# Two cross attentions of a perceiver: scores contracted over 32 rows per head group, half pairs of scores interleaved with the weighing, one transpose per batch

## The diff under test

- `qbd` has J = 4 blocks instead of 16: in it each head sits on its own group's 32 rows. One GpSimd instruction makes it for a whole tile (512 elements per partition instead of 4 x 512).
- A score matmul takes the 32 rows of its group (`quarter[g]`) instead of 128. The scores are issued in two pairs; between the two TensorE weighs the values of batch n-2 (before: of batch n-1, after all four scores), with the two `spread` matmuls now behind that weighing.
- VectorE: maxima of the first pair of batch n, then the reciprocal and one transpose (128x1024) of batch n-1, then the maxima of the second pair. `update` of a tile moves one tile later.
- The keys and values of two batches are evicted by one ScalarE instruction over two banks (`pj` is one tile) instead of two.
- `VB` is spread by two ScalarE and two GpSimd instructions per half tile instead of three and one.
- The weights' columns and rows are permuted on the host accordingly.

```diff
+KB = 256 // 32
-ACT_QUADS, POOL_QUADS = (0, 1, 2), (3,)
...
-        self.VB = [sb(f"vb{n}", [P, BT * 256 // 32, J, G, DH]) for n in range(2)]
+        self.VB = [sb(f"vb{n}", [P, BT * KB, G, J, DH]) for n in range(2)]
...
-        qbd = [sb(f"qbd{n}", [P, BT, J * G, S]) for n in range(2)]
+        qbd = [sb(f"qbd{n}", [P, BT, J, S]) for n in range(2)]
...
-        pj = [ps(f"pj{n}", [P, 512]) for n in range(2)]
+        pj = ps("pj", [P, 2, 512])
...
+        def block_of(p, m, j):
+            r, c = quarter[j], slice(2 * m * KB, 2 * (m + 1) * KB)
+            return (VB[p][r, c, :, j, :].rearrange("p k g d -> p (k g) d"),
+                    VS[r, c, :].rearrange("p k (g d) -> p (k g) d", g=G))
...
         @block.gpsimd
+            def spread_values(t, p, m):
+                wait(pool, s["pv_done"], 4 * (t - 2) + 2 * m + 2)
+                pool.wait_ge(s["v_turned"], 2 * t + m + 1)
+                for j in (2, 3):
+                    block, values = block_of(p, m, j)
+                    nc.gpsimd.tensor_tensor(block, values, zero[quarter[j], :]...,
                                             ALU.add).then_inc(s["v_pool"], 1)
+                    pool.wait_ge(s["v_pool"], 2 * (2 * t + m) + j - 1)
+            def queries(t, p):
                 wait(pool, s["pair_scored"], 8 * (t - 1))
                 nc.gpsimd.tensor_tensor(
-                    qbd[p][:, b, :, :],
-                    QT[:, ds(P * t + S * b, S)].unsqueeze(1).broadcast_to([P, J * G, S]),
-                    con["qmask"].unsqueeze(2).broadcast_to([P, J * G, S]), ALU.mult).then_inc(s["qbd_ready"], 1)
+                    qbd[p][:, :, :, :],
+                    QT[:, ds(P * t, P)].rearrange("p (b q) -> p b q", b=BT).unsqueeze(2).broadcast_to([P, BT, J, S]),
+                    con["qmask"].unsqueeze(1).unsqueeze(3).broadcast_to([P, BT, J, S]),
+                    ALU.mult).then_inc(s["qbd_ready"], 1)
...
+                    if b == 0 and not last:
+                        if first:
+                            pool.wait_ge(s["q_ready"], 4)
+                        queries(t + 1, 1 - p)
+                    if b == 0 and splits:
+                        split_high(nc, pool, s, B, t + 2, p)
+                    if b == 1 and splits:
                         pool.wait_ge(s["spread_ready"], 2 * n + 2)
+                        split_low(nc, pool, s, B, t + 2, p)
+                        pool.wait_ge(s["ctx_split"], 2 * t + 6)
+                    if b >= 2 and not last:
                         pool.wait_ge(s["spread_ready"], 2 * n + 2)
+                        spread_values(t + 1, 1 - p, b - 2)
...
         @block.scalar
-                for c in (2 * h, 2 * h + 1):
-                    act.wait_ge(s["k_mm"], 4 * t + c + 1)
-                    nc.scalar.activation(KT[p][:, c, :], pj[c % 2][:, 0:KVP], ACT.Identity,
-                                         bias=bias[:, 1:2] if biased else 0.0).then_inc(s["k_ready"], 1)
+                act.wait_ge(s["k_mm"], 2 * t + m + 1)
+                nc.scalar.activation(KT[p][:, 2 * m:2 * m + 2, :], pj[:, :, 0:KVP], ACT.Identity,
+                                     bias=bias[:, 1:2] if biased else 0.0).then_inc(s["k_ready"], 1)
...
                     if not last:
                         (key_copies if b % 2 else value_copies)(t + 1, 1 - p, b // 2)
                     if b >= 2 and not last:
-                        spread_values(t + 1, 1 - p, 0, quadrants)
+                        spread_values(t + 1, 1 - p, 0, b - 2)
                     if b < 2 and not first:
-                        spread_values(t, p, 1, quadrants)
+                        spread_values(t, p, 1, b)
...
         @block.vector
+            def turn(n, q):
+                dve.wait_ge(s["exp_done"], 4 * n + 4)
+                wait(dve, s["pv_done"], n - 1)
+                nc.vector.transpose(probsT[q][:, :, :], probs[q][:, :, 0:256]).then_inc(s["p_transposed"], 1)
+            def inverse(n, q):
+                dve.wait_ge(s["exp_done"], 4 * n + 4)
                 wait(dve, s["spread_ready"], 2 * (n - 1))
                 nc.vector.reciprocal(rsum[q][:, :], sums[q][:, :]).then_inc(s["rsum_ready"], 1)
             def tile(t, p, first, last):
                 for b in range(BT):
                     n = 4 * t + b
                     maximum(n, b % 2, 0)
+                    if not begins:
+                        inverse(n - 1, 1 - b % 2)
+                        turn(n - 1, 1 - b % 2)
                     maximum(n, b % 2, 1)
-                    turn(n, b % 2, 0)
-                    if b == 1 and not first:
+                    if b == 3 and not first:
                         finish(t - 1, 1 - p)
-                    if b == 2 and not first:
-                        update(t - 1, 1 - p)
-                    if b == 0 and not (isinstance(t, int) and t < 2):
+                    if b == 0 and not early(t, 2):
+                        update(t - 2, p)
+                    if b == 2 and not early(t, 2):
+                        dve.wait_ge(s["x_updated"], t - 1)
                         norms.take(nc, X, t - 2)
+                    if b in (1, 3) and not last:
+                        values(t + 1, b // 2)
...
         @block.tensor
+            def score(t, p, b, h):
...
+                wait(pe, s["exp_done"], 4 * (n - 1) + 2 * h + 2)
+                for g in (2 * h, 2 * h + 1):
+                    last = nc.tensor.matmul(sc[h][:, g % 2, 0:KV], qbd[p][quarter[g], b, :, :], KT[p][quarter[g], b, 0:KV],
                                             start=True, stop=True)
+                last.then_inc(s["pair_scored"], 1)
...
             def tile(t, p, first, last):
                 for b in range(BT):
-                    score(t, p, b)
+                    score(t, p, b, 0)
+                    if b == 0 and not early(t, 2):
+                        output(t - 2, p)
                     if b >= 2:
-                        spread_rows(t, p, b - 2)
+                        weigh(t, p, b - 2)
                     elif not first:
-                        spread_rows(t - 1, 1 - p, b + 2)
-                    if b == 2 and not first:
-                        output(t - 1, 1 - p)
-                    if b > 0:
-                        weigh(t, p, b - 1)
-                    elif not first:
-                        weigh(t - 1, 1 - p, 3)
+                        weigh(t - 1, 1 - p, b + 2)
+                    score(t, p, b, 1)
                     if not last:
                         project(t + 1, 1 - p, b // 2, 1 - b % 2)
...
-    qmask = np.zeros((P, J * G), f32)
-    qmask[r, G * (r // DH % J) + r // (J * DH)] = 1
+    qmask = np.zeros((P, J), f32)
+    qmask[r, r // DH % J] = 1
```

More of the change, by code:

```diff
@@ L196, in split_high @@
     pool.wait_ge(s["ctx_loaded"], 32 * t + 32)
-    wait(pool, s["k_mm"], 4 * (t - 1))
+    wait(pool, s["k_mm"], 2 * (t - 1))
     nc.gpsimd.tensor_tensor(B.ctx_hl[p][:, :, :], B.ctx_raw[:, :, :],
@@ L255, in cross_attention @@
         QT = sb("qt", [P, T * P])
-        qbd = [sb(f"qbd{n}", [P, BT, J * G, S]) for n in range(2)]
+        qbd = [sb(f"qbd{n}", [P, BT, J, S]) for n in range(2)]
         KT = [sb(f"kt{n}", [P, BT, KVP]) for n in range(2)]
         VT = sb("vt", [P, BT, 256])
-        VS = sb("vs", [P, BT * KB, J * DH])
+        VS = sb("vs", [P, BT * KB, G * DH])
         v256 = [sb(f"v256{n}", [P, BT]) for n in range(2)]
[L261 to L266, removed]
+        probs = [sb(f"probs{n}", [P, G, KV]) for n in range(2)]
+        probsT = [sb(f"probsT{n}", [P, G, 256]) for n in range(2)]
+        nmax = [sb(f"nmax{n}", [P, G]) for n in range(2)]
+        sums = [sb(f"sums{n}", [P, G]) for n in range(2)]
+        rsum = [sb(f"rsum{n}", [P, G]) for n in range(2)]
+        spread = [sb(f"spread{n}", [P, 2, G, J * DH]) for n in range(2)]
         cc = sb("cc", [P, 3, P])
@@ L273, in cross_attention @@
         block = mem.enter_context(nc.Block())
+        quarter = [slice(32 * k, 32 * k + 32) for k in range(4)]
+        q_banks = [sc[0][:, 0, :], sc[0][:, 1, :], sc[1][:, 0, :], sc[1][:, 1, :]]
         def tiles(eng, tile):
@@ L283, in tiles @@
             tile(T - 1, 1, False, True)
+        early = lambda t, n: isinstance(t, int) and t < n
+        def block_of(p, m, j):
+            r, c = quarter[j], slice(2 * m * KB, 2 * (m + 1) * KB)
+            return (VB[p][r, c, :, j, :].rearrange("p k g d -> p (k g) d"),
+                    VS[r, c, :].rearrange("p k (g d) -> p (k g) d", g=G))
         @block.sync
@@ L319, in _ @@
             pool.wait_ge(s["ctx_split"], 4)
-            for h in range(2):
-                wait(pool, s["v_pool"], h)
-                spread_values(0, 0, h)
+            for m in range(2):
+                spread_values(0, 0, m)
             def tile(t, p, first, last):
@@ L329, in tile @@
                     wait(pool, s["rl_done"], n - 1)
[L331 to L344, removed]
@@ L359, in tile @@
-                    if b in (0, 3) and not last:
```

(183 more changed lines are left out.)

88 lines of the change are left out of this document (27 added, 61 removed).

## The program it belongs to

```python
def _L0_xattn_ref(q, k, v, Wq, bq, Wk, bk, Wv, bv, Wo, bo):    # q: (64,32,128), k = v: (64,257,64)
    HEADS, D_K = 16, 8
    qh = (q @ Wq + bq).reshape(B, LQ, HEADS, D_K).transpose(0, 2, 1, 3)
    kh = (k @ Wk + bk).reshape(B, LKV, HEADS, D_K).transpose(0, 2, 1, 3)
    vh = (v @ Wv + bv).reshape(B, LKV, HEADS, D_K).transpose(0, 2, 1, 3)
    scores = jnp.einsum('bhqd,bhkd->bhqk', qh, kh) * (1 / sqrt(D_K))
    attn = jax.nn.softmax(scores, axis=-1)
    out = jnp.einsum('bhqk,bhkd->bhqd', attn, vh)
    return out.transpose(0, 2, 1, 3).reshape(B, LQ, 128) @ Wo + bo
```

## Where the time went without the edit

| | us |
|---|---|
| time, median of three runs | 1140.96 |
| the profiled execution's own time | 1137.67 |
| span of its trace | 1135.9 |
| busy: TensorE, VectorE, ScalarE, GpSimd | 919.1, 787.8, 638.2, 653.8 |
| exponentials (L428), 512 of 128x257 | 0.474 each, and 0.203 each for the read of the sum |
| maxima (L495), 256 of 128x514 | 0.673 each |
| transposes of the probabilities (L503), 256 of 128x512 | 0.701 each |
| first scores, first and second cross attention, start | 32.7 and about 622 |
| last scores of the second start | 881.7 |

### Profiler output for the unedited kernel

One profiled execution on the slowest core, in us unless ns is written; L12 is line 12 of the kernel. 1 busy time (PEld: TensorE's weight loads), 2 busy tenths in 40 slices (PEclk: granted clock), 3 DMA queues, 4 the chain that ended last, 5 costly groups with the idle time before them and its releaser, 6 DMA issues. The chain is left out here.

```text
span 1135.9 us, 39968 instructions
## 1 busy us (share of the span) xinstructions
PE 919.1 (81%) x14428; PEld 791.6 (70%) x14429; DVE 787.8 (69%) x1782; ACT 638.2 (56%) x2010; POOL 653.8 (58%) x717
## 2 busy tenths in 40 slices
PE   2799999999689999796993899998999445549983
PEld 1678877788578889654992788787877334439872
DVE  6678788878677777653647688887888664566544
ACT  2788988888534444342422788888888321214330
POOL 4888888888222222134752888888887132027772
PEclk9899999999899999976996899999999776559996
DMA  7111111110400000010125110111110000101124
GB/s 225 35 26 39 37 31 25 37 37 2 168 2 1 0 0 0 1 38 14 49 77 220 44 37 24 37 37 30 26 37 3 2 1 1 37 17 49 51 47 134
DMA packets 24521, 47.67 MB, mean 42 GB/s; under 512 B 4800, under 2 KB 16576, under 8 KB 23808
## 3 DMA queue, kind: packets, MB, share of 16 engines
q1 hardware_dynamic: 20480, 38.56, 11.3%
q0 software_dynamic: 3968, 8.13, 2.6%
HBM read 39.47 MB, written 7.21 MB: 41 GB/s over the span
## 5 line engine op out<-in xcount | busy, mean ns | idle before, releaser
L428 ACT ACTIVATE x_probs<-x_sc,x_nmax 128x257 f32<-128x257 f32 x512 | 236.0, 474 | 66.8 <-DVE x_nmax L495 64.3
L572 PE MATMUL x_sc<-x_kt,x_qbd 128*128 128x257 f32 x1024 | 252.5, 390 | 4.3 <-ACT x_probs L428 2.8
L503 DVE STREAM_TRANSPOSE x_probsT<-x_probs 128x512 f32<-128x512 f32 x256 | 179.5, 701 | 82.5 <-ACT x_probs L428 79.3
L572 PEld LDWEIGHTS x_sc<-x_kt,x_qbd 128*128 128x128 f32 x1024 | 179.2, 191 | 39.0 <-ACT x_probs L428 13.4
L495 DVE TENSOR_REDUCE x_nmax<-x_sc 128x2 f32<-128x514 f32 x256 | 164.8, 673 | 22.9 <-PE x_sc L572 22.2
L307 POOL TENSOR_TENSOR x_qbd<-x_qt,consts 128x512 f32<-128x512 f32 x128 | 136.1, 1063 | 41.5 <-DVE x_qt L449 11.1
L408 ACT COPY cross_vb<-x_vs 32x512 f32<-32x512 f32 x192 | 117.4, 611 | 3.2
L591 PE MATMUL x_oacc<-x_probsT,cross_vb 128*32 128x32 f32 x8192 | 98.0, 199 | 11.2 <-DVE x_probsT L503 10.5
L428 ACT ACTIVATION_READ_ACCUMULATOR x_probs<-x_sc,x_nmax 128x1 f32 x512 | 103.9, 203 | 0.0
L1226 POOL DMA_INDIRECT f_rows<-inbox,source x62 | 63.8, 1030 | 69.4 <-POOLq L962 48.5
L558 PE MATMUL x_pj<-cross_ctx_hl,cross_whi 128*128 128x258 f32 x256 | 81.6, 340 | 25.9 <-POOL cross_ctx_hl L204 23.9
(11 more groups left out here) (227 smaller groups left out, 1847.8 us busy)
## 6 DMA issues: line engine op xcount, KB each, us to landing
cross_ctx_raw<-in_ctx SPq DMA_DIRECT2D x64, 258.0 KB, 3.8
w<-in_f_w SPq DMA_DIRECT2D x1, 3456.0 KB, 12.9
w<-in_f_w SPq DMA_DIRECT2D x1, 3072.0 KB, 10.6
inbox<-rows SPq DMA_DIRECT2D x2, 1024.0 KB, 4.5
rows<-f_outbox SPq DMA_DIRECT2D x8, 256.0 KB, 4.1
w<-in_f_w SPq DMA_DIRECT2D x1, 1728.0 KB, 18.6
w<-in_f_w SPq DMA_DIRECT2D x1, 1536.0 KB, 13.9
x<-in_x SPq DMA_DIRECT2D x2, 512.0 KB, 4.6
```

Source lines behind the costliest of these rows:

```text
L428: nc.scalar.activation(probs[q][:, j, :], sc[j // 2][:, j % 2, 0:KV], ACT.Exp, bias=nmax[q][:, j:j + 1], accum_out=sums[q][:, j:j + 1]).th ...
L503: nc.vector.transpose(probsT[q][:, 2 * h:2 * h + 2, :], probs[q][:, 2 * h:2 * h + 2, 0:256]).then_inc(s["p_transposed"], 1)
L572: last = nc.tensor.matmul(sc[j // 2][:, j % 2, 0:KV], qbd[p][:, b, G * j:G * (j + 1), :], KT[p][:, b, 0:KV], start=True, stop=True)
```

## Measured

The kernel now needs 23.4% more time.

The kernel after takes 1403.95 us (median of four runs, 1402.86 to 1407.29) beside 1138.62 us for the kernel before on the same chip: 1.2337 times as long, with a 95% interval of 1.2292 to 1.2382. The profiled execution took 1404.68 us, its span is 1402.9 us.

What follows compares the result with a forecast made beforehand. GpSimd was taken as the new bound: 12.75 us of work plus 15 gaps of 0.15 us gives 15.0 us per tile, 1.4 less than 16.4; times 32 saves 45 us, less a little for stalls: 1098 us, between 1075 and 1130.

Steps and rivals of the forecast that it cites:

- the work of the other engines: Per four-batch tile: GpSimd's work falls from 13.82 to 12.75 us, ScalarE's from 14.65 to about 13.2 us.
- GpSimd as the bound: Per tile, GpSimd's 12.75 us of work plus 15 gaps of 0.15 us makes 15.0 us, the new bound.
- a pair takes half: Score matmuls on different 32-row groups overlap, so a pair of them takes half the time on TensorE.
- frees about 4 us of TensorE per tile: Overlapping score pairs free about 4 us of TensorE's 15.45 us busy time in each 16.4 us tile.
- The strongest way to the other side: Pairs do not overlap, each batch runs in a row, clock falls: tile 16.6 us, kernel 1147 us; chance of slower 0.06.
- two buffers of each tile absorb such moves: Stalls between engines cost little, since each tile has two buffers; only a little taken off the 45 us saving.

## Looking back

### Why the prediction was wrong

It was forecast that the change saves 1.4 us per tile of four batches (16.4 to 15.0 us) and gives 1098 us, with a chance of 0.06 for a slower kernel; it took 1403.95 us, and a tile 25.11 us.

The main cause is the granted clock of TensorE, and it comes from the score matmuls that use 32 of 128 rows. In both cross attentions the clock was 0.50 (but for the start of each), against 0.99 before. With the scores put back on all 128 rows, and VectorE's concatenation of a tile's results moved back to the second batch of the next tile, the kernel took 1105.97 us with clock 1.00; with the latter alone and 32 rows 1341.14 us with clock 0.50: the rows cost 235 of the 298 us between 1403.95 and 1105.97. With 32 rows, no overlap, and everything else as in the 1105.97 us kernel, it took 1545.61 us, a tile 29.66 us instead of 14.99. Those are the same instructions over the same columns at half the clock. The kernel before, with its scores cut to 32 rows and nothing else changed, went from 1140.08 to 1165.26 us and from a clock of 0.99 to 0.71. That rows are what matters is shown by these runs; why the chip does so is not, nor whether it is the rows of the matmuls or of their weight loads, nor why the clock still rises at times in the old order.

The second cause is a new wait. The concatenation of a tile moved to the fourth batch of the next one, and ScalarE's copy of the last key's values, in the third, waits 4.9 us for it, TensorE behind it 1.9 us. Moving it to the second batch alone gave 1341.14 us: 63 us.

- Right: score matmuls on different groups of 32 rows overlap. The four groups of a batch took 0.72 us at full clock instead of 2.00, and a pair at half clock 1.23 us where the same pair on one group of rows took 2.08. But the prediction read from this that TensorE's array time only gets cheaper, and took the clock as given.
- Right: the work of the other engines. GpSimd's tile came to 12.5 us of work (12.75 forecast), ScalarE's to 12.6 (13.2 forecast). At full clock, with 128 rows and the new wait removed, the tile took 14.99 us where 15.0 was forecast. The agreement is of the sum and not of its reason: the forecast named GpSimd as the bound, and in that tile TensorE was busy all 14.99 us, with scores that were not made cheaper.
- The step that failed: that a pair takes half and this "frees about 4 us of TensorE per tile", at a clock taken as unchanged. What it freed was lost to the clock. At 0.50 a pair took 1.23 us, more than the 1.1 us of a pair on 128 rows at full clock, and the rest of TensorE's work slowed as well (the weighing of a batch from 0.76 to 1.08 us). In place of 15.45 - 4 = 11.45 us per tile, TensorE was busy 22.98 us of 25.11, and 22.84 of 22.84 with the new wait removed. So TensorE and not GpSimd set the pace.
- The strongest way to the other side did name a clock that falls, "with a less busy TensorE", and priced it with the rest at 0.2 us per tile, 1147 us. The condition was wrong and so was the size. TensorE was not less busy: with the new wait removed it was busy 240.00 of 240 us and the clock stayed down. It used fewer rows. And a clock that goes to half on an engine that is busy 15.45 of 16.4 us cannot cost 0.2 us: by those rows, 15.45 us less the 4 us of the overlap, doubled, makes an estimate of 22.9 us per tile, and 22.84 us were measured without the new wait. That it agrees so closely is in part luck, as not every piece doubled.
- Missed, and put at almost nothing in the sum: the wait on the concatenation, worth 63 us alone. It was in the diff, `if b == 3` for `if b == 1`, against a wait on `concat_ready` in ScalarE's third batch. The forecast held that two buffers of each tile absorb such moves; here ScalarE's copy for tile t+1, in the third batch of tile t, goes into the buffer of tile t-1, which the moved concatenation reads one batch later.

The Trainium skill, "TensorE: Matmul & The Clock Gate", Part 1, says that the clock depends on how busy TensorE has been recently, and that sustained matmul activity releases it. The trace of the kernel before agrees: TensorE was busy 1.45 of the 4 us from 38 us at 0.50, 4.00 of the next 4 us at 0.78, and had 1.00 from 46 us. The kernel with 32-row scores and the new wait removed does not: busy 240.00 of 240 us, and 0.50 throughout. The measurement decides; the busy time that a profile shows is not by itself what the clock follows.

The same page, Part 3, tells to slice matmuls of a small contraction by groups of 32 rows so that they run at the same time. The trace agrees on the overlap (0.72 us for 2.00), and the kernel was 235 us slower with 32-row scores (1341.14 for 1105.97 us).

### What to carry to other kernels

Before narrowing matmuls to a part of the array on an engine that is near its bound, price the whole stage at half clock, and look at the granted clock of the first run before anything else: a TensorE that is busy all the time at 0.50 is a loss of the clock, not of the schedule. A wide matmul whose extra rows are zeros can be the faster one: the scores of the kernel before, with 96 of 128 rows zero in the query block, gave 1140.08 us at clock 0.99, and the same kernel with its scores on 32 rows 1165.26 us at 0.71. The 1105.97 us are not yet a kernel to use: its scores sum all four groups. A right one in the new order needs the zeros back and was not run; by an estimate GpSimd would then have 12.5 + 3 x 1.04 = 15.6 us of work in a tile, for three more query blocks, which is more than the 14.99 us. And when an operation moves by a batch, follow each buffer that it reads to its next writer: two buffers absorb a move only up to that point.

### What the runs showed of the hardware that was not expected

- With instructions, order and column count alike, 128 rows in the score matmuls ran at a granted clock of 1.00 and 32 rows at 0.50, with TensorE busy throughout in both (14.99 of 14.99 us and 29.66 of 29.66 us). Scores were a little over half of TensorE's time (eight pairs of 2.08 us in 29.66 us); the rest used all 128 rows in both.
- The clock can also go both ways in one stage: 0.91, 0.74 and 1.00 in three windows of 20 us with 128 rows and the wait on the concatenation, 0.93 and 0.50 in the old order with 32 rows. The kernel with the concatenation in the second batch and each 32-row pair issued twice took about 1549 us three times and 1356 us once.
- In the first cross attention, ScalarE's eviction of two banks in one instruction, 0.69 us for 128x516, replaced two of 0.49 us each that took 0.85 us together; its spreads kept their 0.61 us.
